# A Hadamard-domain convolution: step 1 on two f16 halves of x, the program unrolled, and three PSUM banks in turn in fill and drain

## What was changed

Step 1 becomes f16: ScalarE casts x to xhi, GpSimd subtracts to xlo, and TensorE sums xhi and xlo times an f16 copy of the matrix, eight matmuls of 128 columns where four f32 ones stood. The slot of xin is released by xlo instead of by step 1. All rounds are unrolled in Python; there is no loop on the engines. In the fill step 1 takes the banks S1, S4 and S5 in turn, and in the drain steps 4 and 5 take three banks each. Half of the fill's step-1 groups run ahead of the preparation of the constants, where one did, and w_nat lies in the tile of `under`. The operations on f1, f2, f4, f6 and f7 and their engines stay.

```diff
+    XH = 4
...
+    AT_X_HI, AT_X_LO = AT_1 + 3, AT_1 + 2
     TAIL = G + 6
+    ALL = B * G
...
+        xhi = sb("xhi", [L, XH, TPB, L], f16)
+        xlo = sb("xlo", [L, XH, TPB, L], f16)
...
-        w_nat = sb("w_nat", [L, P, HALF, C], f32)
+        w_nat = under
...
+        S1_FILL = (S1, S4, S5)
+        S4_DRAIN, S5_DRAIN = (S4, S1, 2), (S5, S2, 3)
+        DRAIN_4, DRAIN_5 = ALL - G + 2, ALL - G + 1
...
+        CONSTS_AT = G // 2
...
-        def rounds(eng, one_round):
-            for n in range(2 * G):
-                one_round(n // G, n // G, n % G)
-            with eng.Fori(1, PAIRS - 1) as it:
-                for n in range(2 * G):
-                    one_round(it * 2 + n // G, n // G, n % G)
-            for n in range(2 * G):
-                one_round(B - 2 + n // G, n // G, n % G)
-            for n in range(TAIL):
-                one_round(B + n // G, n // G, n % G)
+        def bank_1(n):
+            return S1_FILL[n % 3] if n < G else S1
+
+        def bank_4(n):
+            return S4_DRAIN[(n - DRAIN_4) % 3] if n >= DRAIN_4 else S4
+
+        def bank_5(n):
+            return S5_DRAIN[(n - DRAIN_5) % 3] if n >= DRAIN_5 else S5
...
+            def load_xin(n):
+                b, k, q = chunk(n)
+                wait_count(sp, xlo_ready, n + CPC - CPC * XS)
+                sp.dma_start(xin[:, k % XS, :, :], x_v[b, :, q, :]).then_inc(xin_in[k % XS], 16)
...
-            def step1(b, s, g):
-                k = g // CPC
-                if g % CPC == 0:
-                    pe.wait_ge(xin_in[k % XS], 16 * (NCH // XS * b + k // XS + 1))
-                wait_count(pe, f1lo_ready, G * b + g)
+            def step1(n):
+                pe.wait_ge(xlo_ready, n + 1)
+                wait_count(pe, f1lo_ready, n - 2 if n < G else n)
                 for t in range(TPB):
-                    mm = nc.tensor.matmul(ps[:, S1, t * L:(t + 1) * L], xin[:, k % XS, g % CPC * TPB + t, :], h32[:],
-                                          start=True, stop=True)
+                    for part in (xhi, xlo):
+                        mm = nc.tensor.matmul(ps[:, bank_1(n), t * L:(t + 1) * L], part[:, n % XH, t, :], h32xh[:],
+                                              start=(part is xhi), stop=(part is xlo))
                 mm.then_inc(step1_done, 1)
...
-                wait_count(pe, f7lo_ready, G * b + g)
+                    pe.wait_ge(f6lo_ready, n + G)
...
+                wait_count(pe, y_ready, n - 2 if n > DRAIN_5 else n)
...
+            pe.wait_ge(h32x_ready, 1)
+            for n in range(CONSTS_AT):
+                step1(n)
...
+            for n in range(ALL + TAIL):
+                if n < ALL:
+                    step3(n, 0)
+                if n + AT_2 < ALL:
+                    step2(n + AT_2)
+                if n + AT_1 < ALL:
+                    step1(n + AT_1)
+                if 0 <= n + AT_4 < ALL:
+                    step4(n + AT_4)
+                if n < ALL:
+                    step3(n, 1)
+                if 0 <= n + AT_5 < ALL:
+                    step5(n + AT_5)
...
+            def x_hi(n):
+                b, g = divmod(n, G)
+                k = g // CPC
+                if g % CPC == 0:
+                    act.wait_ge(xin_in[k % XS], 16 * (NCH // XS * b + k // XS + 1))
+                wait_count(act, step1_done, n + 1 - XH)
+                nc.scalar.copy(xhi[:, n % XH, :, :].rearrange("p c j -> p (c j)"),
+                               xin[:, k % XS, g % CPC * TPB:(g % CPC + 1) * TPB, :].rearrange("p c j -> p (c j)")
+                               ).then_inc(xhi_ready, 1)
+
+            def f1_hi(n):
+                b, g = divmod(n, G)
+                act.wait_ge(step1_done, n + 1)
+                nc.scalar.copy(f1hi[:, b % 2, :, g * TPB:(g + 1) * TPB, :].rearrange("j r cb ca -> j r (cb ca)"),
+                               ps[:, bank_1(n), :].rearrange("j (q r) -> j r q", r=R)).then_inc(f1hi_ready, 1)
+
...
+            act.wait_ge(h32_in, 16)
+            nc.scalar.copy(h32xh[:], h32[:]).then_inc(h32x_ready, 1)
+            for n in range(XH):
+                x_hi(n)
+            for n in range(CONSTS_AT):
+                f1_hi(n)
+                x_hi(n + XH)
...
+            for n in range(ALL + TAIL):
+                if 0 <= n - 1 < ALL:
+                    from_step3(n - 1, 1)
+                if n + AT_X_HI < ALL:
+                    x_hi(n + AT_X_HI)
+                if n < ALL:
+                    from_step3(n, 0)
+                if n + AT_2 < ALL:
+                    f2_hi(n + AT_2)
+                if n + AT_1 < ALL:
+                    f1_hi(n + AT_1)
+                if 0 <= n + AT_4 < ALL:
+                    f7_hi(n + AT_4)
...
+            def x_lo(n):
+                g = n % G
+                pool.wait_ge(xhi_ready, n + 1)
+                nc.gpsimd.tensor_tensor(
+                    xlo[:, n % XH, :, :].rearrange("p c j -> p (c j)"),
+                    xin[:, g // CPC % XS, g % CPC * TPB:(g % CPC + 1) * TPB, :].rearrange("p c j -> p (c j)"),
+                    xhi[:, n % XH, :, :].rearrange("p c j -> p (c j)"), ALU.subtract).then_inc(xlo_ready, 1)
...
+            for n in range(AT_X_LO):
+                x_lo(n)
+            for n in range(ALL + 1):
+                if n < ALL:
+                    subtract_under(n)
+                if n > 0:
+                    f6_lo(n - 1)
+                if n < ALL:
+                    f6_hi(n)
+                if n + AT_X_LO < ALL:
+                    x_lo(n + AT_X_LO)
```

More of the change, by code:

```diff
@@ L28, in spectral_conv_kernel @@
     XS = 4
+    XH = 4
     FR = 4
-    PAIRS = B // 2
-    assert PO == BANK and RPG == 2 and C == HALF * L and B % 2 == 0 and B >= 6 and G == 16
+    assert PO == BANK and RPG == 2 and C == HALF * L and B >= 4 and G == 16
     W_SCALE = 16.0
@@ L78, in spectral_conv_kernel @@
         h32q = sb("h32q", [L, L], f32)
+        h32xh = sb("h32xh", [L, L], f16)
         h32h = sb("h32h", [L, L], f16)
@@ L102, in spectral_conv_kernel @@
         h_ready = sem("h_ready")
+        h32x_ready = sem("h32x_ready")
+        xhi_ready = sem("xhi_ready")
+        xlo_ready = sem("xlo_ready")
         step1_done = sem("step1_done")
@@ L122, in spectral_conv_kernel @@
         block = ctx.enter_context(nc.Block())
[L124 to L130, removed]
         def wait_count(eng, semaphore, value):
-            if not isinstance(value, int) or value > 0:
+            if value > 0:
                 eng.wait_ge(semaphore, value)
-        def rounds(eng, one_round):
-            for n in range(2 * G):
-                one_round(n // G, n // G, n % G)
-            with eng.Fori(1, PAIRS - 1) as it:
-                for n in range(2 * G):
-                    one_round(it * 2 + n // G, n // G, n % G)
-            for n in range(2 * G):
-                one_round(B - 2 + n // G, n // G, n % G)
-            for n in range(TAIL):
-                one_round(B + n // G, n // G, n % G)
+        def bank_1(n):
+            return S1_FILL[n % 3] if n < G else S1
@@ L160, in store_y, with chunk @@
[L160 to L173, removed]
+            def chunk(n):
+                b, g = divmod(n, G)
+                return b, g // CPC, slice(g * TPB, (g + CPC) * TPB)
@@ new lines, in load_xin, with load_xy, store_y @@
+            def load_xin(n):
+                b, k, q = chunk(n)
+                wait_count(sp, xlo_ready, n + CPC - CPC * XS)
+                sp.dma_start(xin[:, k % XS, :, :], x_v[b, :, q, :]).then_inc(xin_in[k % XS], 16)
+            def load_xy(n):
+                b, k, q = chunk(n)
+                wait_count(sp, y_out[k % XS], 16 * (NCH // XS * b + k // XS))
+                sp.dma_start(xy[:, k % XS, :, :], x_v[b, :, q, :]).then_inc(xy_in[k % XS], 16)
+            def store_y(n):
+                b, k, q = chunk(n)
+                sp.wait_ge(y_ready, n + CPC)
+                sp.dma_start(out_v[b, :, q, :], xy[:, k % XS, :, :]).then_inc(y_out[k % XS], 16)
@@ L175, in _ @@
             sp.dma_start(h32[:], h_outer).then_inc(h32_in, 16)
-            for k in range(XS):
-                load_xin(0, k)
+            for n in range(0, CPC * XS, CPC):
+                load_xin(n)
             sp.dma_start(ident[:], eye).then_inc(consts_in, 16)
@@ L185, in _ @@
                 sp.dma_start(w_nat[:, p, :, :], w_v[:, p, :, :]).then_inc(w_in, 16)
[L186 to L204, removed]
+            for n in range(CPC * XS, AT_1 - 1 + CPC * XS, CPC):
+                load_xin(n)
+            for n in range(0, ALL + TAIL, CPC):
+                ahead = n + AT_1 - 1 + CPC * XS
+                if ahead < ALL:
+                    load_xin(ahead)
+                if 0 <= n + AT_5 - 1 - CPC < ALL:
+                    store_y(n + AT_5 - 1 - CPC)
+                if 0 <= n + AT_5 - 1 + CPC * (XS - 2) < ALL:
+                    load_xy(n + AT_5 - 1 + CPC * (XS - 2))
             for k in range(XS):
@@ L228, in step2, with step3 @@
                             ps[:, S2, t * L:(t + 1) * L],
```

(227 more changed lines are left out.)

64 lines of the change are left out of this document (10 added, 54 removed).

## The computation

```python
def reference(x, L0_conv_v, L0_conv_W, L0_conv_T):
    # x (32, 256, 64, 64) f32; v, T (2, 64, 64); W (2, 256, 256); H is the 64 x 64 Hadamard matrix (entries +1, -1)
    def _L0_conv_ref(x, v, W, T):
        ...
        f1 = jnp.einsum('bchw,wk->bchk', x, H)
        f2 = jnp.einsum('bchw,hk->bckw', f1, H)
        f3 = v[:, None, None, :, :] * f2[None]
        f4 = jnp.einsum('poc,pbchw->pbohw', W, f3)
        f5 = jnp.sign(f4) * jnp.maximum(jnp.abs(f4) - T[:, None, None, :, :], 0.0)
        f6 = f5.sum(axis=0)
        f7 = jnp.einsum('bchw,wk->bchk', f6, H) / n
        f8 = jnp.einsum('bchw,hk->bckw', f7, H) / n
        return f8 + x
```

## Where the time went without the edit

| | |
|---|---|
| time, median of 3 runs | 2685.82 us (2677.88 to 2689.57) |
| the profiled execution's own time, span | 2686.3 us, 2684.5 us |
| granted TensorE clock, mean over the span | 0.969 |
| busy: TensorE, VectorE, ScalarE, GpSimd | 2560.0, 2212.5, 2166.9, 1526.2 us |
| GpSimd's operations per group: f6, f6lo, f6hi | 1270, 1157, about 610 ns |
| fill: distance of the step-1 groups in the chain of waits | 3.5 us (10 groups from 23.0 to 58.1 us), matmuls at about half clock |
| drain: distance of the step-4 groups in the chain of waits | 3.27 us (15 groups from 2626.7 to 2675.8 us), matmuls at about half clock |
| DMA | 407.90 MB, 152 GB/s |

### One profiled run, no edit

One profiled execution on the slowest core, in us unless ns is written; L12 is line 12 of the kernel. 1 busy time (PEld: TensorE's weight loads), 2 busy tenths in 40 slices (PEclk: granted clock), 3 DMA queues, 4 the chain that ended last, 5 costly groups with the idle time before them and its releaser, 6 DMA issues.

```text
span 2684.5 us, 60603 instructions
## 1 busy us (share of the span) xinstructions
PE 2560.0 (95%) x19465; PEld 1670.9 (62%) x19465; DVE 2212.5 (82%) x4098; ACT 2166.9 (81%) x4614; POOL 1526.2 (57%) x1540
## 2 busy tenths in 40 slices
PE   5999999999999999999999999999999999999985
PEld 4566666666666666666666666666666666666642
DVE  1688878888887888888888887888888888788883
ACT  1888878888887888888888887887888888788881
POOL 0566656656565665656656565665656656566660
PEclk6999999999999999999999999999999999999995
DMA  4245555555555555555555555555555555555445
GB/s 117 69 118 166 165 143 166 166 150 161 157 162 149 162 162 154 165 147 162 165 150 164 158 160 146 162 162 153 165 144 165 166 150 160 148 163 161 133 116 143
DMA packets 800389, 407.90 MB, mean 152 GB/s; under 512 B 12464, under 2 KB 800048, under 8 KB 800048
## 3 DMA queue, kind: packets, MB, share of 16 engines
q1 hardware_dynamic: 800048, 403.56, 53.0%
HBM read 269.29 MB, written 134.22 MB: 150 GB/s over the span
## 4 chain that ended last, share of the span: by engine, by line
PE 92%; DVE 2%; issue 2%; ACT 2%; SPq 0%; DMA 0%; ACTq 0%
PE ps L216 18%; PE ps L240 16%; PE ps L243 16%; PE ps L241 16%; PE ps L253 9%; PE ps L227 8%; PE ps L262 4%; PE ps L261 4%; DVE f7lo L398 1%; DVE over L387 1%; ACT over L323 1%; ACT under L325 1%; ACT ps L322 1%; DVE f1lo L373 0%; DVE f2lo L380 0%
## 5 line engine op out<-in xcount | busy, mean ns | idle before, releaser
L451 POOL TENSOR_TENSOR f<-over,under 128x512 f32<-128x512 f32 x512 | 650.1, 1270 | 1057.7 <-DVE over L393 1057.7
L240 PE MATMUL ps<-wTlo,f2hi 128*128 128x512 f16 x2048 | 780.5, 381 | 50.4 <-issue 48.2
L241 PE MATMUL ps<-wThi,f2hi 128*128 128x512 f16 x2048 | 781.1, 381 | 0.0
L322 ACT ACTIVATE ps<-ps,vt 128x256 f32<-128x256 f32 x1024 | 458.9, 448 | 399.0 <-PE ps L243 348.7
L387 DVE SCALAR_TENSOR_TENSOR over<-ps,vt,over 128x256 f32<-128x256 f32 x1024 | 495.3, 484 | 300.6 <-ACT under L325 300.5
L463 POOL TENSOR_TENSOR f6lo<-f,f6hi 128x512 f16<-128x512 f32 x512 | 592.4, 1157 | 41.4 <-POOL f L451 2.2
L243 PE MATMUL ps<-wThi,f2lo 128*128 128x512 f16 x2048 | 615.2, 382 | 0.0
L216 PE MATMUL ps<-h,xin 128*128 128x128 f32 x4096 | 590.1, 289 | 25.8 <-DVE f1lo L373 20.2
L325 ACT ACTIVATE under<-ps,neg_vt 128x256 f32<-128x256 f32 x1024 | 577.1, 564 | 0.0
L323 ACT ACTIVATE over<-ps,neg_vt,vt 128x256 f32<-128x256 f32 x1024 | 570.5, 557 | 0.0
L216 PEld LDWEIGHTS ps<-h,xin 128*128 128x128 f32 x4096 | 517.6, 198 | 29.6 <-issue 17.9
(11 more groups left out here) (28 smaller groups left out, 2804.5 us busy)
## 6 DMA issues: line engine op xcount, KB each, us to landing
xin<-in_x_dram SPq DMA_DIRECT2D x256, 512.0 KB, 3.7
xy<-in_x_dram SPq DMA_DIRECT2D x256, 512.0 KB, 4.9
out_dram<-xy SPq DMA_DIRECT2D x256, 512.0 KB, 3.5
w_nat<-in_W_dram SPq DMA_DIRECT2D x2, 256.0 KB, 3.0
h<-in_h_outer_dram SPq DMA_DIRECT2D x1, 64.0 KB, 1.8
ident<-in_eye_dram SPq DMA_DIRECT2D x1, 64.0 KB, 5.3
h<-in_h_inner_dram SPq DMA_DIRECT2D x1, 64.0 KB, 3.8
h32q<-in_h_outer_dram SPq DMA_DIRECT2D x4, 16.0 KB, 2.9
```

The source lines that it names most:

```text
L240: nc.tensor.matmul(bank, f2hi[:, g % 2, k, half, :], wTlo[:, half, :], start=(half == 0), stop=False)
L241: nc.tensor.matmul(bank, f2hi[:, g % 2, k, half, :], wThi[:, half, :], start=False, stop=False)
L322: nc.scalar.activation(bank[:, 0:C], bank[:, 0:C], ACT.Copy, scale=vt[:, 0, 0, r:r + 1])
L451: nc.gpsimd.tensor_tensor(f6[:, g % 2, :, :].rearrange("i k o -> i (k o)"), over[:, g % FR, :, :].rearrange("i k o -> i (k o)"), under[:, ...
```

## Measured

Run time went down by 6.7%.

The changed kernel takes 2504.78 us (2503.99 to 2506.63), against 2687.39 us for the kernel before in the same comparison; the ratio is 0.9328, with a 95% interval of 0.9304 to 0.9351. It is clearly faster, but 110 us slower than the forecast of 2395 us and outside the forecast range.

A forecast was written before the change was run, and what follows sets the result against it. ScalarE's work was to bound the round at 4.42 us, 4.48 us with waits. From 2686 us, 193 (rounds), 48 (loop turns), 27 (fill) and 21 (drain) came off, giving 2397; predicted 2395 us, range 2350 to 2455.

The forecast's parts named there:

- shorter full rounds: Steady rounds: 4.87 us falls to 4.48 us, 0.39 us each over some 495 full rounds, giving 193 us.
- loop turns: Without the loop, TensorE's 48.2 us idle ahead of step 3's first matmul goes: 3.4 us for each of 14 turns.
- fill: Start of the kernel: with three banks a group takes about 1.7 us instead of 3.5, some 27 us off.
- drain: End of the kernel: a group falls from 3.3 to about 1.9 us, TensorE at half clock, some 21 us off.
- I allow 0.06 us for waits between them: Steady rounds: waits between the four engines add 0.06 us to ScalarE's 4.42 us, making 4.48 us a round.
- So the limit passes from TensorE to ScalarE: Steady rounds: TensorE falls to 4.37 us, ScalarE sets the pace at 4.42 us, all four engines within 6%.
- The strongest rival, a stretched GpSimd: Steady rounds: GpSimd's new subtraction stretches its round from 4.2 to 5.2 us, about 2760 us; any slower outcome had 0.03.

## Afterwards

### Why the forecast had the direction right and the size wrong

The forecast was 2397 us by its sum, and 2504.8 us was measured. The sum was 2686 - 193 (shorter full rounds) - 48 (loop turns) - 27 (fill) - 21 (drain). The 181 us between the two profiled spans are 55 + 74 + 37 + 15 us in the same order (the first two parted by a kernel with step 1 put back on f32 and all else as changed, 2556.2 us). The first term alone is 138 us short of its forecast; the other three gave 126 us where 96 were forecast, which hides 30 us of that.

**The main cause of the outcome.** The f16 step did free TensorE: step 1 went from 0.95 to 0.46 us a round. The round could then have been 4.54 us, where ScalarE is full, as it was once xlo was made a round earlier. It was 4.746, because the new operand xlo closes a ring of waits through four engines. GpSimd makes xlo at the end of its round, behind f, f6lo and f6hi. TensorE waits for it ahead of step 1, with step 4 and the second half of step 3 behind. ScalarE and VectorE work on that half of step 3, and GpSimd's next f waits for them. The ring is 9.49 us long in the chain of waits, and as xlo is made for two rounds later, a round can't be shorter than 4.745 us. The measured mean is 4.746, only 0.12 us under the 4.86 before. That makes 55 us where 193 were forecast. Of the 138 us between, the ring took (4.746 - 4.541) x 476 = 98. The other 41 are the forecast's own sum: it had 4.48 us for 4.54, and 495 full rounds for 476.

That this is the cause was shown from both sides. With xlo made three rounds ahead instead of two, by one constant, the kernel took 2406.3 us. With the lead kept at two and xlo only moved ahead of f6lo and f6hi, which shortens the ring by 1.6 us and leaves every engine its work, it took 2407.1 us. Waits for x were not in it: from 200 to 2400 us of the changed kernel no engine waits for a DMA. With the shortened ring and a lead of one round the median round was 7.82 us, where the ring's length gave 7.86, and the kernel took 4320.5 us.

**"I allow 0.06 us for waits between them"**, the four engines, is the step that failed. The forecast compared the sums of work of each engine (TensorE 4.37, ScalarE 4.42, VectorE 4.32, GpSimd 4.2 us a round) and took the largest. The sums were right within 4%: VectorE and GpSimd of the changed kernel were busy 4.25 and 4.06 us a round (busy time over 512), and ScalarE's sum was 0.12 us too low. With the ring out of the way the round was 4.54 us and the time 2406 us, with ScalarE busy 199.85 us of 200. That this is close to the forecast of 2395 is in part luck: shorter rounds gave 152 us there instead of 193, and turns, fill and drain 128 instead of 96. What was never added up is the longest path that comes back to its own start. All its parts stood in the trace before: GpSimd's f, f6lo and f6hi 1.27, 1.10 and 0.6 us, a subtraction of 1.16, step 1 at the price of step 4, step 4 and half of step 3 about 2.4 with the last matmuls' end, ScalarE 1.4, VectorE 1.5, together some 9.4 us, and the lead of two rounds stood in the diff (`AT_1 + 2` for `AT_X_LO`).

**"So the limit passes from TensorE to ScalarE"** was wrong for the changed kernel, where no engine is full. ScalarE is busy 95% of the span, but with the ring broken the same 200 us held 441 of its instructions instead of 423. It was right for the kernel without the ring, where ScalarE's work is 86% of the chain that ended last.

**Loop turns, 48 us forecast, 74 us measured.** That unrolling takes the idle time away was right. The size was read from TensorE's idle time alone, and that time stands at 13 places, not at 14. Behind each gap TensorE runs at the clock's 1.2 GHz level for a while: at one turn it is idle for 5.13 us, and then the six 512-column matmuls of step 3 start 0.43 us apart instead of 0.22. With the f32 step kept and the rest as changed the mean round fell from 5.016 to 4.861 us, 74 us over 476 rounds. The Trainium skill, "Runtime: NRT & Kernel Launch", section "Instruction fetch mechanics", says that a taken branch out of the fetched window makes the engine wait for its instructions. The gaps at the turns, and their absence in the unrolled code, agree with this; no run here shows the fetch itself.

**Fill, 27 us forecast, 37 us measured.** That the one bank held the fill back was right. The forecast took 1.7 us for a group, set by GpSimd or the loads. With step 1 on f32 and the same three banks the matmuls of a group took 1.13 to 1.16 us instead of 2.06, the granted clock was 0.94 instead of 0.50, and the fill ended 41 us earlier. Part of that is not the banks': the second group started at 17.05 us in the kernel before, and eight groups were through at 15.1 us in this one, because half of them now run ahead of the constants. The forecast has no term for it, and no run parts the two. The f16 split takes 4 us back. In the first half of the fill the changed kernel's chain of waits does lie on the loads and on GpSimd's xlo (1.05 us a group), in the second half on ScalarE, with f1hi (0.49 us) and xhi (0.52 us) in turn.

**Drain, 21 us forecast, 15 us measured.** The later groups of the drain come about 2.07 us apart in the chain of waits (nine distances of f7lo from 2479.2 to 2497.9 us), near the forecast 1.9, but not for its reason, TensorE at half clock: the granted clock from 2479 to 2498 us was 0.91, and VectorE was busy for 12.0 of these 19 us and TensorE for 10.5. So the nearness is luck. The first four distances of the 17, from 2457.1 to 2470.0 us, are still 3.2 us, as before, at a clock of 0.55. They belong to groups 494 to 498: after the last full round the groups up to 497 still have one bank, as `bank_4` turns to three from group 498 on (`DRAIN_4 = ALL - G + 2`). So 13 distances became shorter, by 1.1 us each, where the forecast took 15, by 1.4.

**The strongest rival, a stretched GpSimd, did not happen.** The forecast feared that GpSimd's round would stretch to 5.2 us beside busier neighbours. The new subtraction took 1162 ns, where the like one took 1157 ns before, and f went from 1270 to 1274 ns. The Trainium skill, "GPSIMD Engine Reference", section "Specifications", names contention between GpSimd and VectorE's instructions that run in a 2-port mode or have two SBUF inputs. The trace agrees as far as it goes: all of VectorE's large operations here read PSUM as one input.

### What to carry to other kernels

Where engines hand work around, compute two bounds for a round: the largest sum of work of one engine, and for every ring of waits its length divided by the number of rounds that it spans. When a change adds a producer to an in-order engine, ask what stands ahead of it in that engine's round, who waits for it, and how many rounds of lead it has; one more round of lead, or a place ahead of work that is waited for later, can cost nothing: either was worth 98 us here. The marks of the ring in this trace were rounds of two alternating lengths (4.67 and 4.82 us), no engine full, and a chain of waits that passed through four engines.

### What the runs showed of the hardware that was not expected

The price of a gap on TensorE goes beyond the gap. Behind the 13 gaps of the loop's turns, 2.79 to 5.13 us each and 48.2 us in sum, the granted clock fell: at seven of them all six 512-column matmuls behind the gap came about 0.43 us apart instead of 0.22, at the other six the clock fell after one to five of them. The gaps went with 74 us of time. The fill shows the same from the other side: f32 matmuls with pauses ran at a granted clock of 0.50 and took 2.06 us a group, and without pauses, at 0.94, 1.13 to 1.16 us.
